# Queries packed two heads per column, and maximum-pass matmuls moved inside the attention step

## The chip, the cores and the metric
The kernel runs on all 8 cores of one Trainium2 chip as one program without communication between cores. A batch of two sequences is spread so that cores 0 to 3 (one die) hold the first sequence and cores 4 to 7 the second; within a die each core computes the first attention for all 1024 tokens of its sequence and the later layers for a quarter of the rows. The metric is the device time of the slowest core, in microseconds (us). A core has five engines, each with a program of its own: TensorE (PE, matmuls into the accumulation memory PSUM), VectorE (DVE), ScalarE (ACT), GpSimd (POOL) and SyncE (SP, which here issues all DMA transfers). They meet at semaphores.

## The reference
The input is 2 x 1024 x 128. Four layers follow one another; two of them cost the time:

```
x = x + attn_a(layernorm(x))                    # 16 heads of 8, relative bias, keys 0..1023
   scores = q k^T / sqrt(8) + rel_emb[h, i - j + L - 1];  softmax over keys;  out = p v
x = x + ffn(layernorm(x))                       # as written here it comes to y = LN(..) * ln_g + ln_b
x = x + attn_b(layernorm(x), ...)               # 16 heads of 8, causal, with an output projection
x = x + ffn(layernorm(x))
```

The index `i - j + L - 1` of the bias runs past the table's 511 entries for most pairs and is clamped there, so only the first four blocks of 128 queries meet a bias that varies ("far" blocks, `FAR = 4`); for the others it is a constant of the row, which the softmax drops.

## The kernel before
**Queries and keys.** Scores need more than bfloat16, so each of the 8 dimensions of a head is held as 6 rows of bfloat16 parts (`SLOTS = 6`, `ROWS = 48`), followed by 3 rows that carry the negated row maximum in three parts (`FULL_ROWS = 51`); 64 rows (`TILE`) are reserved per head. Keys `k2` hold two heads per column: the even head in partitions 0 to 63, the odd one in 64 to 127. Queries `q2` hold one head per column: the other head's 64 partitions are zeros, so that a matmul over all 128 partitions with the pair's keys gives this head's scores alone.

**Work units.** The attention runs over 16 groups n: `c = n // 4` is a chunk of 256 queries, `g = n % 4` a group of 4 heads. For a group there are

- 16 *score* units of the maximum pass (`make_score`, matmul at L628): 128 queries against 512 keys in one PSUM bank of the four `work` banks; VectorE reduces it to row maxima (L1079; L1086 where a far bias is added first);
- `combine`, the split of the maxima on GpSimd, `maxima` (L635) and a way through DRAM (L466, L471) which puts the negated maxima into the spare rows of `q2`;
- 16 *steps* (`step`, L648): keys block jb by 256 queries for heads r and r + 2, two matmuls of 256 columns (p = 0, 1) into one of three `ring` banks. In far blocks each of them is followed by three matmuls with the identity (L655) that add the bias parts. ScalarE takes the exponential of the bank (L877);
- one *weigh* after each second step (L673): four heads, each into 9 columns of the array at its own column strip, 256 columns of fp32. A weigh of block jb stands one block behind (`LAG = 1`).

Between steps also stand `turn` (L683) and, from the second chunk on, the normalisations and the second attention of the chunk before (`attend_b`: bscore L742, bT L752, bweigh L764 and so on).

**The order.** `program()` writes one list, and every engine walks it and does its own items. At each slot (one step) it puts the step first, then what is planned there: one score unit of group n + 1 (first six slots) or n + 2 (last ten), then the others; a weigh comes behind. Score units of groups 0 and 1 are ordered `kh, h, ib`, later ones `ib, h, kh`. A score unit waits for VectorE to release its bank; a step waits for the exponential three steps before.

**Start and transfers.** The rows of keys and queries are built for group 0 by matmuls (`akrows`, `aqrows`), and for the other groups written to DRAM (L429) and loaded again (L435, L442). The constant rows of both DRAM arrays are written from a tile of ones and one of zeros (L499). The zero halves of `q2` are written by VectorE for group 0 (L1221) and by ScalarE for the others (`zero_rest`, L827). SyncE issues all of it, in its one queue, with the bias tables (L450, L459).

## Time and profile before
| | |
|---|---|
| times of three runs | 395.18, 402.57, 394.33 us (median 395.18) |
| the profiled execution, span of its slowest core (core 0) | 394.3 us |
| spans of the other cores | 384.1 to 390.7 us |
| first step on core 0 | 49.75 us |
| main loop, 16 groups | 49.8 to 344.8 us |
| last chunk's second attention | 344.8 to 394.3 us |
| busy: PE, DVE, ACT, POOL | 334.0, 259.7, 227.0, 78.6 us |

The profile names no time of its own for the execution beside the span; the span of the slowest core, 394.3, is that of the run with 394.33 to the tenth, so nothing that matters lies around it. Busy time is the union of an engine's instructions. A matmul's row is longer than the time that it holds the array, since matmuls follow each other in a pipeline: the distance between two starts tells what one costs. An "x8" in a row of a timeline means that eight records were merged.

### The profile page before, as it was taken

What the parts mean: (1) busy time and instruction counts of PE and PEld (TensorE: products, weight loads), DVE (VectorE), ACT (ScalarE), POOL (GpSimd) and SP (SyncE); (2) the same over time, 40 slices, a digit from 0 to 9 for tenths busy, and PEclk for the clock granted to TensorE, in tenths of its full rate; (3) what the DMA queues carried; (4) which work ended last, traced back from release to release, by engine and by line L of the source; (5) the groups of instructions that cost most, each with busy time, mean ns of one, the idle gap of its engine ahead of it and who ended that gap; (6) DMA issues with size and microseconds to landing.
All of it is one profiled execution on the core that took longest, in us unless ns stands there. A gap on an engine that the chain in (4) does not pass through costs nothing.

```text
span 394.3 us, 8625 instructions; the slowest of 8 cores (384.1 to 394.3 us)
## 1 busy us (share of the span) xinstructions
PE 334.0 (85%) x3316; PEld 178.5 (45%) x3367; DVE 259.7 (66%) x646; ACT 227.0 (58%) x430; POOL 78.6 (20%) x175
## 2 busy tenths in 40 slices
PE   5872666989999998999997897999899599896882
PEld 2420423545555455555542443545454255444661
DVE  8784651656776897786679776787987323260873
ACT  8571041455564655677664675778567589604660
POOL 6531016040621123010114121011232100130001
PEclk9995686999999999999998998999999899999998
DMA  5686699495875956260000011000002100000000
GB/s 110 159 212 139 187 195 221 113 211 140 262 199 158 259 107 206 67 178 0 3 2 7 0 43 40 3 4 2 3 2 64 23 4 2 2 3 2 2 2 6
DMA packets 31321, 32.93 MB, mean 84 GB/s; under 512 B 2624, under 2 KB 25296, under 8 KB 31280
## 3 DMA queue, kind: packets, MB, share of 16 engines
q1 hardware_dynamic: 31280, 32.37, 32.6%
q8 instruction: 27, 0.44, 0.5%
q14 instruction: 14, 0.11, 0.1%
HBM read 27.15 MB, written 5.21 MB: 82 GB/s over the span
## 4 chain that ended last, share of the span: by engine, by line
PE 51%; DMA 14%; DVE 13%; SPq 8%; issue 6%; ACT 6%; POOL 1%; POOLq 0%; ACTq 0%; DVEq 0%
PE work L648 11%; PE work L673 10%; PE work L628 6%; DVE row_max L1079 5%; PE work L655 5%; PE work L752 4%; DMA m_rows<-mx_rows 4%; DMA k2b<-kb_rows 4%; PE work L789 4%; SPq L429 3%; SPq L478 3%; DMA hankel<-rel_f_rows 2%; PE work L764 2%; DMA k_rows<-parts 2%; PE work L742 2%
## 5 line engine op out<-in xcount | busy, mean ns | idle before, releaser
L877 ACT ACTIVATE probs<-work 128x512 f32<-128x512 f32 x256 | 146.1, 599 | 85.2 <-PE work L648 48.2
L1079 DVE TENSOR_REDUCE row_max<-work 128x1 f32<-128x512 f32 (+1 forms) x240 | 145.8, 633 | 60.8 <-PE work L628 47.1
L648 PE MATMUL work<-q,k 128*128 128x256 bf16 x512 | 109.5, 282 | 4.3 <-DMA q<-m_rows 2.7
L628 PE MATMUL work<-k,q 128*128 128x512 bf16 x215 | 84.6, 400 | 18.7 <-DMA q<-q_rows 7.2
L673 PE MATMUL work<-probs,v_aug 128*9 128x256 f32 x1024 | 81.6, 388 | 1.4 <-ACT probs L877 0.4
L648 PEld LDWEIGHTS work<-q,k 128*128 128x128 bf16 x512 | 42.0, 99 | 70.7 <-ACT probs L877 36.6
L1167 DVE TENSOR_REDUCE minus_bmax<-work 128x1 f32<-128x256 f32 (+3 forms) x32 | 26.0, 819 | 23.9 <-PE work L743 23.9
L655 PE MATMUL work<-hankel_p,ident_b 128*128 128x256 bf16 (+1 forms) x288 | 39.8, 257 | 0.0
L628 PEld LDWEIGHTS work<-k,q 128*128 128x128 bf16 x256 | 25.5, 100 | 31.6 <-issue 15.8
L1296 POOL TENSOR_TENSOR x<-x,att 128x64 f32<-128x64 f32 x16 | 5.1, 322 | 166.8 <-DVE att L1109 166.8
L1265 POOL TENSOR_TENSOR rstd<-var_eps,minus_half 128x2 f32<-128x2 f32 (+2 forms) x22 | 15.1, 688 | 93.8 <-DVE var_eps L1013 93.8
L1086 DVE CUSTOM_DVE_ANT_1 work<-work,hankel 128x512 f32<-128x512 f32 (+2 forms) x48 | 26.6, 561 | 9.5 <-DMA hankel<-rel_f_rows 8.7
L673 PEld LDWEIGHTS work<-probs,v_aug 128*9 128x9 f32 x1024 | 16.1, 88 | 33.9 <-issue 23.2
L655 PEld LDWEIGHTS work<-hankel_p,ident_b 128*128 128x128 bf16 x288 | 27.2, 99 | 4.8 <-issue 0.3
L947 ACT ACTIVATE xT<-work,minus_bmax 128x256 f32<-128x256 f32 (+3 forms) x16 | 12.7, 794 | 19.3 <-DVE minus_bmax L1167 17.9
L789 PE MATMUL work<-k2b 128*128 128x512 bf16 x68 | 17.8, 419 | 4.3 <-POOL k2b L1336 4.1
L742 PE MATMUL work<-k2b,q2b 128*128 128x512 bf16 (+1 forms) x41 | 13.1, 358 | 8.1 <-DMA k2b<-kb_rows 4.9
L947 ACT ACTIVATE xT_keys<-work,minus_bmax 128x256 f32<-128x256 f32 (+3 forms) x16 | 12.7, 794 | 4.5 <-DVE minus_bmax L1167 4.2
L752 PE MATMUL work<-ident,xT 128*128 128x128 f32 x80 | 11.7, 277 | 3.1 <-ACT xT_keys L947 1.8
L789 PEld LDWEIGHTS work<-k2b 128*128 128x128 bf16 x71 | 7.4, 106 | 13.9 <-POOL k2b L1336 4.1
L752 PE MATMUL work<-ident,xT_keys 128*128 128x128 f32 x80 | 11.5, 274 | 0.9 <-ACT xT L947 0.5
L752 PEld LDWEIGHTS work<-ident,xT 128*128 128x128 f32 x80 | 9.1, 141 | 5.5 <-ACT xT_keys L947 2.3
(146 smaller groups left out, 344.9 us busy)
## 6 DMA issues: line engine op xcount, KB each, us to landing
hankel_p<-rel_p_rows SPq DMA_DIRECT2D x8, 1536.0 KB, 10.7
hankel<-rel_f_rows SPq DMA_DIRECT2D x8, 1024.0 KB, 9.1
k<-k_rows SPq DMA_DIRECT2D x6, 256.0 KB, 4.6
q<-q_rows SPq DMA_DIRECT2D x8, 192.0 KB, 4.0
k_rows<-parts SPq DMA_DIRECT2D x6, 192.0 KB
q_rows<-parts SPq DMA_DIRECT2D x6, 192.0 KB, 7.5
kb_rows<-kq_parts SPq DMA_DIRECT2D x18, 64.0 KB, 2.1
k2b<-kb_rows SPq DMA_DIRECT2D x6, 192.0 KB, 3.8
```

Source lines behind the costliest of these rows:

```text
L628: end(nc.tensor.matmul(ps[:, :], q2[:, GH * g + h, q0:q0 + P], k2[:, 2 * g + h // 2, HALF * kh:HALF * (kh + 1)], start=True, stop=True))
L648: last = nc.tensor.matmul(dst, k2[:, 2 * g + p, P * jb:P * (jb + 1)], q2[:, GH * g + 2 * p + r, W * c:W * (c + 1)], start=True, stop=True)
L655: last = nc.tensor.matmul(dst[:, 0:P * blocks], ident_b[:, :], hankel_p[n % 2][:, 2 * p + r, part, P * first:P * (first + blocks)], start= ...
L673: last = nc.tensor.matmul(acc[32 * h:32 * h + VW, 0:W], v_aug[:, jb, GH * g + h, :], probs[at % BUFS][:, r, W * p:W * (p + 1)], start=(jb ...
L742: nc.tensor.matmul(ps[:, k0:k1], q2b[c % 2][:, p, :], k2b[:, p, k0:k1], start=True, stop=True)
L752: last = nc.tensor.transpose(ps[:, P * jb:P * (jb + 1)], probs_b[p % 2][:, P * jb:P * (jb + 1)], ident[:, :])
L789: nc.tensor.matmul(ring[i % RING][:, :], zeros[:, 0:P], zeros[:, 0:HALF], start=True, stop=True)
L877: nc.scalar.activation(probs[at % BUFS][:, r, :], ring[s % RING][:, :], ACT.Exp).then_inc(exp_made, 1)
L947: nc.scalar.activation(probs_b[p % 2][:, 0:keys], ps_of(unit)[:, 0:keys], ACT.Exp, bias=minus_bmax[:, c % 2, p:p + 1]).then_inc(unit_moved, 1)
L1079: last = nc.vector.tensor_reduce(maxima[:, kh:kh + 1], ps[:, 0:near], AX.X, ALU.max)
L1086: last = nc.vector.tensor_tensor_reduce(out=far, in0=far, in1=bias, scale=1.0, scalar=LOWEST, op0=ALU.add, op1=ALU.max, accum_out=maxima[: ...
L1167: nc.vector.tensor_reduce(minus_bmax[:, c % 2, p:p + 1], ps_of(unit)[:, 0:W * (c + 1)], AX.X, ALU.max, negate=True).then_inc(bmax_made, 1)
```

## The change
`q2` now holds two heads per column like `k2`, and nothing is zero. A score matmul reads the 48 rows of its own head (partitions 0 to 47 or 64 to 111), a step's matmul the 51 rows of its own, so both use one half of the array's rows. In a step the two matmuls come first and the bias matmuls afterwards, three for both halves of the bank instead of three for each; the second one no longer clears the bank's state (`start=(p == 0)`). A score unit that follows a step in the list is issued inside it, between p = 0 and p = 1 (`between`), and the score units of groups 2 and up are ordered so that the one inside an even-head step is of an odd head and the other way round. The zeroing on VectorE and ScalarE goes, `aqrows` is moved by one instruction, one transfer of 3 rows of ones takes the place of four of 16 rows each, and loads of keys and queries bring 51 and 48 rows a head instead of 64.

```diff
@@ -91,7 +91,12 @@
     if n < 2:
 
         return [("score", n, ib, h, kh) for kh in range(2) for h in range(GH) for ib in range(CB)]
-    return [("score", n, ib, h, kh) for ib in range(CB) for h in range(GH) for kh in range(2)]
+    return [("score", n, ib, 2 * p + 1 - r, kh) for ib in range(CB) for p in range(2) for kh in range(2) for r in range(2)]
+
+
+def first_far(n):
+
+    return next(unit for unit in score_units(n) if unit[4] == 1)
 
 
 def early(n):
...
         vB = sb("vB", [P, NB, H, VW])
-        q2 = sb("q2", [P, H, T], BF16)
+        q2 = sb("q2", [P, PAIRS, T], BF16)
         k2 = sb("k2", [P, PAIRS, T], BF16)
...
@@ -432,14 +435,15 @@
                 sp.wait_ge(rows_stored["k"], 16 * SLOTS)
                 src = k_rows[g].rearrange("(q r) s t -> r s q t", r=2)
                 for r in range(2):
-                    sp.dma_start(k2[TILE * r:TILE * (r + 1), 2 * g:2 * g + 2, :], src[r]).then_inc(rows_loaded[g], 16)
+                    sp.dma_start(k2[TILE * r:TILE * r + FULL_ROWS, 2 * g:2 * g + 2, :], src[r][0:FULL_ROWS])\
+                      .then_inc(rows_loaded[g], 16)
 
             def load_q(g, piece, done):
                 sp.wait_ge(rows_stored[piece], 16 * SLOTS)
                 src = q_rows[g].rearrange("(q r) s t -> r s q t", r=2)
                 t = PIECES[piece]
                 for r in range(2):
-                    sp.dma_start(q2[TILE * r:TILE * (r + 1), GH * g + r:GH * (g + 1):2, t], src[r][:, :, t])\
+                    sp.dma_start(q2[TILE * r:TILE * r + ROWS, 2 * g:2 * g + 2, t], src[r][0:ROWS, :, t])\
                       .then_inc(done, 16)
 
             def load_bias(n):
...
-                    sp.dma_start(q2[64 * r + ROWS:64 * r + FULL_ROWS, GH * g + r:GH * (g + 1):2, W * c:W * (c + 1)],
+                    sp.dma_start(q2[64 * r + ROWS:64 * r + FULL_ROWS, 2 * g:2 * g + 2, W * c:W * (c + 1)],
                                  m_rows[n, :, r].rearrange("a p b t -> a p (b t)")).then_inc(mx_loaded, 16)
 
             def store_kb(c):
...
-            for i, (rows, const) in enumerate(((k_rows, ones), (q_rows, zeros))):
-                sp.wait_ge(ones_made, i + 1)
-                for half in range(2):
-                    sp.dma_start(rows[2 * half:2 * half + 2, :, ROWS:TILE].rearrange("g h i t -> (g h) i t"), const)\
-                      .then_inc(ones_stored, 16)
+            sp.wait_ge(ones_made, 1)
+            sp.dma_start(k_rows[:, :, ROWS:FULL_ROWS].rearrange("g h i t -> (g h) i t"), ones[0:H * (FULL_ROWS - ROWS)])\
+              .then_inc(ones_stored, 16)
             sp.wait_ge(rel_f_stored, 16)
             load_bias(0)
             store_rows("k", ("k0", "k1"), 1, slice(0, T))
             store_rows("q0", ("q0",), 1, PIECES["q0"])
             sp.wait_ge(rel_split, 2)
             sp.dma_start(rel_p_rows, rel_p[:, :, :]).then_inc(rel_p_stored, 16)
-            sp.wait_ge(ones_stored, 64)
+            sp.wait_ge(ones_stored, 16)
             load_k(1)
             load_q(1, "q0", rows_loaded[1])
             load_bias(1)
...
                     wait_taken(pe, ("aqrows",))
-                    pe.wait_ge(first_zeroed, 2)
                 elif 0 < n < GROUPS and unit == score_units(n)[0]:
                     pe.wait_ge(rows_loaded[g], 64)
-                    pe.wait_ge(rest_zeroed, 2)
                 elif c == 1 and unit == score_units(n)[0]:
                     pe.wait_ge(later_loaded[g], 32)
                 q0 = W * c + P * ib
-                end(nc.tensor.matmul(ps[:, :], q2[:, GH * g + h, q0:q0 + P],
-                                     k2[:, 2 * g + h // 2, HALF * kh:HALF * (kh + 1)], start=True, stop=True))
+                rows = slice(TILE * (h % 2), TILE * (h % 2) + ROWS)
+                end(nc.tensor.matmul(ps[:, :], q2[rows, 2 * g + h // 2, q0:q0 + P],
+                                     k2[rows, 2 * g + h // 2, HALF * kh:HALF * (kh + 1)], start=True, stop=True))
 
             def make_maxima(unit):
                 n = unit[1]
...
@@ -642,19 +643,23 @@
                     pe.wait_ge(mx_loaded, 32 * (n + 1))
                 if s >= RING:
                     pe.wait_ge(exp_made, s - RING + 1)
+                rows = slice(TILE * r, TILE * r + FULL_ROWS)
+                dst = ring[s % RING].rearrange("k (p q) -> k p q", p=2)
+                for p in range(2):
+                    if p and between:
+                        make_score(between)
+                    last = nc.tensor.matmul(dst[:, p], k2[rows, 2 * g + p, P * jb:P * (jb + 1)],
+                                            q2[rows, 2 * g + p, W * c:W * (c + 1)], start=(p == 0), stop=True,
+                                            skip_group_check=True)
                 far = far_blocks(c, jb)
-                for p in range(2):
-                    dst = ring[s % RING][:, W * p:W * (p + 1)]
-                    last = nc.tensor.matmul(dst, k2[:, 2 * g + p, P * jb:P * (jb + 1)],
-                                            q2[:, GH * g + 2 * p + r, W * c:W * (c + 1)], start=True, stop=True)
-                    if far:
-                        if jb == NB - FAR + CB * c and r == 0 and p == 0:
-                            pe.wait_ge(hankel_p_loaded[n % 2], 16 * loads_of(n))
-                        first, blocks = far
-                        for part in range(3):
-                            last = nc.tensor.matmul(dst[:, 0:P * blocks], ident_b[:, :],
-                                                    hankel_p[n % 2][:, 2 * p + r, part, P * first:P * (first + blocks)],
-                                                    start=False, stop=True, skip_group_check=True)
+                if far:
+                    if jb == NB - FAR + CB * c and r == 0:
+                        pe.wait_ge(hankel_p_loaded[n % 2], 16 * loads_of(n))
+                    first, blocks = far
+                    for part in range(3):
+                        last = nc.tensor.matmul(dst[:, :, 0:P * blocks], ident_b[:, :],
+                                                hankel_p[n % 2][:, r:GH:2, part, P * first:P * (first + blocks)],
+                                                start=False, stop=True, skip_group_check=True)
                 last.then_inc(score_made, 1)
 
             def weigh(n, jb):
...
                     "qrows": make_rows, "bscore": make_bscore, "bT": make_bT, "bweigh": make_bweigh,
                     "bturn": make_bturn, "battT": make_battT, "project": make_project}
-            for item in PROGRAM:
+            for before, item, after in zip((None,) + PROGRAM, PROGRAM, PROGRAM[1:] + (("end",),)):
                 if item[0] == "step":
-                    step(*item[1:])
+                    step(*item[1:], after if after[0] == "score" else None)
                 elif item[0] == "weigh":
                     weigh(*item[1:])
                 elif item[0] == "warm":
                     warm(item[1])
-                elif item[0] in make:
+                elif item[0] in make and not (item[0] == "score" and before[0] == "step"):
                     make[item[0]](item)
 
         @block.scalar
...
                                      scale=SCALE).then_inc(unit_moved, 1)
-
-            def zero_rest(r):
-
-                other = slice(TILE * (1 - r), TILE * (2 - r))
-                act.wait_ge(ones_made, 2)
...
                 wait_made(act, unit)
-                for r in range(2):
-                    rows = slice(TILE * r, TILE * (r + 1))
-                    last = nc.scalar.activation(q2[rows, r:GH:2, 0:W],
-                                                ps_of(unit)[rows, :].rearrange("p (q t) -> p q t", q=2), ACT.Copy)
-                last.then_inc(unit_moved, 1)
+                nc.scalar.activation(q2[:, 0:2, 0:W], ps_of(unit).rearrange("p (q t) -> p q t", q=2), ACT.Copy)\
+                  .then_inc(unit_moved, 1)
 
...
                     cast(*item[1:])
-                    if item[1:] == ("q1", 1):
-                        zero_rest(1)
                 elif item[0] == "split":
                     if item[1] == CH - 1:
...
                 if near < HALF:
-                    if block == CB * c and h == 0:
+                    if unit == first_far(n):
                         dve.wait_ge(hankel_loaded[n % 2], 16 * loads_of(n))
                     far = ps[:, near:HALF].rearrange("q (b f) -> q b f", f=P)
                     table = hankel[n % 2][:, h]
...
-            for r in range(2):
-                other = slice(TILE * (1 - r), TILE * (2 - r))
-                nc.vector.memset(q2[other, r:GH:2, :], 0.0).then_inc(first_zeroed, 1)
             nc.vector.memset(acc[:, :], 0.0).then_inc(dve_consts, 1)
             nc.vector.memset(row_max[:, :, :, :], LOWEST)
             for item in PROGRAM:
```

**TensorE, a step pair without bias in group 1** (work is a PSUM bank; L648 are step matmuls, L628 score matmuls, L673 weighs). Before:

```order
L673 MATMUL work<-probs,v_aug 9x256 x4
L648 MATMUL work<-q,k 128x256 x2
L628 MATMUL work<-k,q 128x512
L648 MATMUL work<-q,k 128x256 x2
L628 MATMUL work<-k,q 128x512
L673 MATMUL work<-probs,v_aug 9x256 x4
```

In the changed kernel (L651 step, L629 score, L678 weigh):

```order
L678 MATMUL work<-probs,v_aug 9x256 x4
L651 MATMUL work<-q,k 128x256
L629 MATMUL work<-k,q 128x512
L651 MATMUL work<-q,k 128x256 x2
L629 MATMUL work<-k,q 128x512
L651 MATMUL work<-q,k 128x256
L678 MATMUL work<-probs,v_aug 9x256 x4
```

Each score matmul now stands between the two of its step; the count is the same.

**TensorE, a step pair with bias on both blocks, in the same group.** Before (L655 adds the bias):

```order
L648 MATMUL work<-q,k 128x256
L655 MATMUL work<-hankel_p,ident_b 128x256 x3
L628 MATMUL work<-k,q 128x512
L648 MATMUL work<-q,k 128x256
L655 MATMUL work<-hankel_p,ident_b 128x256 x3
L648 MATMUL work<-q,k 128x256
L655 MATMUL work<-hankel_p,ident_b 128x256 x3
L628 MATMUL work<-k,q 128x512
L673 MATMUL work<-probs,v_aug 9x256 x4
```

In the changed kernel (L660 adds the bias):

```order
L651 MATMUL work<-q,k 128x256
L629 MATMUL work<-k,q 128x512
L651 MATMUL work<-q,k 128x256
L660 MATMUL work<-hankel_p,ident_b 128x512 x3
L651 MATMUL work<-q,k 128x256
L629 MATMUL work<-k,q 128x512
L651 MATMUL work<-q,k 128x256
L660 MATMUL work<-hankel_p,ident_b 128x512 x3
L678 MATMUL work<-probs,v_aug 9x256 x4
```

The six bias matmuls of a step became three of twice the columns, behind both step matmuls and the score.

**SyncE's queue at the start**, from the store of the bias table (probs holds it) to the row stores. Before:

```order
L494 DMA rel_f_rows<-probs 16x640
L499 DMA k_rows<-k2b 8x16x1024 x2
L499 DMA q_rows<-k2b 8x16x1024 x2
L450 DMA hankel<-rel_f_rows 128x4x512
L429 DMA k_rows<-parts 12x8x1024 x6
L429 DMA q_rows<-parts 12x8x256 x6
```

In the changed kernel:

```order
L498 DMA rel_f_rows<-probs 16x640
L501 DMA k_rows<-k2b 16x3x1024
L454 DMA hankel<-rel_f_rows 128x4x512
L432 DMA k_rows<-parts 12x8x1024 x6
L432 DMA q_rows<-parts 12x8x256 x6
```

Three of four constant stores are gone; all others stand in the same order.

## Rows read from the trace of the kernel before

**Rows 1.** The slowest core of the profiled execution.
```profile
core 0: 394.3 us, clock 0.948
```

**Rows 2.** Windows by stage, core 0: busy us (instructions) of each engine, granted clock.
```profile
core 0: us, PE busy (x) PEld busy (x) DVE busy (x) ACT busy (x) POOL busy (x), PEclk, DMA share, GB/s
49.80:98.00 48.20, 39.37 (x329) 20.85 (x336) 25.37 (x70) 20.73 (x39) 12.31 (x27) 0.89 0.77 178
98.00:132.50 34.50, 34.18 (x321) 19.15 (x327) 24.23 (x71) 19.29 (x38) 10.21 (x15) 1.00 0.76 201
132.50:147.50 15.00, 14.58 (x138) 7.27 (x140) 14.45 (x57) 9.50 (x20) 4.27 (x10) 1.00 0.68 185
147.50:202.10 54.60, 52.36 (x554) 29.36 (x563) 39.19 (x94) 36.81 (x83) 6.72 (x22) 1.00 0.29 84
202.10:218.30 16.20, 14.12 (x114) 5.45 (x116) 15.57 (x50) 9.52 (x19) 5.46 (x12) 0.89 0.02 6
218.30:271.00 52.70, 49.19 (x486) 24.62 (x493) 38.88 (x68) 37.19 (x78) 6.72 (x22) 0.97 0.07 17
271.00:288.20 17.20, 15.64 (x191) 7.71 (x193) 15.88 (x46) 11.43 (x26) 4.28 (x10) 1.00 0.01 2
288.20:304.10 15.90, 15.64 (x157) 8.34 (x159) 12.82 (x29) 11.68 (x27) 5.12 (x12) 1.00 0.12 29
304.10:344.80 40.70, 33.30 (x461) 17.65 (x463) 13.86 (x29) 29.80 (x55) 2.56 (x9) 0.96 0.06 12
```

**Rows 3.** Groups by line and shape: busy, mean ns, idle.
```profile
L648 PE MATMUL work<-q,k 128*128 128x256 bf16 x512 | 109.5, 282 | 4.3 <-DMA q<-m_rows 2.7 <-issue 0.4
```

**Rows 4.** TensorE in order of time as group 2 begins: start us, length us.
```profile
96.41 0.38 PE L648 MATMUL work<-q,k 128*128 128x256 bf16 x2
96.62 0.38 PE L628 MATMUL work<-k,q 128*128 128x512 bf16 x1
96.93 0.62 PE L673 MATMUL work<-probs,v_aug 128*9 128x256 f32 x8
97.48 0.83 PE L648 MATMUL work<-q,k 128*128 128x256 bf16 x4
```

**Rows 5.** Order of time around one maxima transpose.
```profile
208.97 0.22 PE L635 MATMUL work<-ident_b,mx_parts 128*24 128x128 bf16 x1 [1.79 <-POOL mx_parts L1290]
...
209.12 0.39 PE L628 MATMUL work<-k,q 128*128 128x512 bf16 x1
```

**Rows 6.** VectorE and ScalarE back to back: start, length.
```profile
22.79 4.88 DVE L1079 TENSOR_REDUCE row_max<-work 128x1 f32<-128x512 f32 x8 [0.38 <-PE work L628]
...
96.39 1.09 ACT L877 ACTIVATE probs<-work 128x512 f32<-128x512 f32 x2 [0.49 <-PE work L648]
```

**Rows 7.** Chain of waits, pieces up to the first step: start us, us.
```profile
22.66 8.71 DMA k_rows<-parts
...
40.40 6.40 DMA m_rows<-mx_rows
...
49.75 0.61 PE work L648 x2
```

**Rows 8.** SyncE's queue in order of time: start, issuing time.
```profile
11.34 1.39 SPq L499 DMA_DIRECT2D k_rows<-k2b  x2
...
14.86 1.51 SPq L450 DMA_DIRECT2D hankel<-rel_f_rows  x1
16.49 6.92 SPq L429 DMA_DIRECT2D k_rows<-parts  x6
```

**Rows 9.** Window of the row stores.
```profile
18.00:30.00 12.00, 9.43 (x37) 3.36 (x36) 9.18 (x21) 8.70 (x8) 3.28 (x2) 0.97 0.88 222
```

**Rows 10.** Zeroing on ScalarE and VectorE, and ScalarE's next work.
```profile
4.60 5.32 ACT L827 ACTIVATE q<-k2b 64x6144 bf16<-64x6144 bf16 x1
10.96 0.60 ACT L813 ACTIVATE xT<-work 128x512 f32<-128x512 f32 x1 [1.04 <-PE work L561]
...
1.93 0.91 DVE L1221 MEMSET q<- 64x1024 uint32 x1 [0.27 <-issue]
```

More of the change, by code:

```diff
@@ L180, in attend_b @@
     return out
-PROGRAM = program()
+PROGRAM = tuple(program())
 ON_SCALAR = ("maxima", "xT", "q", "aqrows", "yT", "kqv", "qrows", "bscore", "bweigh", "battT")
@@ L321, in layers @@
         flip_made = sem("flip_made")
-        first_zeroed = sem("first_zeroed")
-        rest_zeroed = sem("rest_zeroed")
         ones_made = sem("ones_made")
@@ L635, in make_maxima, with step @@
                 end(nc.tensor.matmul(ps[0:24, 0:P], mx_parts[:, n % 2], ident_b[:, :], start=True, stop=True))
-            def step(n, jb, r):
+            def step(n, jb, r, between):
                 c, g = n // GROUPS, n % GROUPS
@@ L821, in move_q @@
                                      scale=SCALE).then_inc(unit_moved, 1)
-            def zero_rest(r):
-                other = slice(TILE * (1 - r), TILE * (2 - r))
-                act.wait_ge(ones_made, 2)
-                nc.scalar.activation(q2[other, GH + r::2, :], zeros[other, :].unsqueeze(1).broadcast_to([TILE, 6, T]),
-                                     ACT.Copy).then_inc(rest_zeroed, 1)
             def place_slots():
@@ L969, in _ @@
             place_slots()
-            zero_rest(0)
             move = {"maxima": move_maxima, "akrows": move_akrows, "aqrows": move_aqrows, "xT": move_xT, "q": move_q, "yT": move_yT, "kqv": move_kqv, "krows": move_krows,
@@ L1375, in later_constants @@
                 elif n == 3:
-                    pool.wait_ge(ones_stored, 64)
-                    pool.wait_ge(rest_zeroed, 2)
+                    pool.wait_ge(ones_stored, 16)
                     wait_made(pool, score_units(1)[0])
```

## The prediction
> **What bounds the kernel now.** I read the cores first: the slowest, core 0, spans 394.3 us [rows 1]. The sum below is made against core 0's 394.3; the median of the three runs, 395.18, is 0.9 above it. Then the windows by stage [rows 2]: in groups 2 and 3 (98.0 to 132.5) TensorE is busy 34.18 of 34.50 us, VectorE 24.23, ScalarE 19.29. TensorE is the bound there, also in groups 5 to 7, 9 to 11 and 13. In groups 4, 8 and 12, where a chunk's normalisations fall on VectorE, that engine is busy 14.45 of 15.00, 15.57 of 16.20 and 15.88 of 17.20: little can be won. Groups 0 and 1 carry a DMA share of 0.77 and run at a mean clock of 0.89. Third, the order of time on TensorE [rows 4]: a step's two matmuls start at 96.41 and the score at 96.62, 0.21 later although each lasts 0.28 [rows 3], so they are pipelined and 256 columns cost 0.108 us; the 512 columns of a score cost 0.216 by the same measure. But the weigh starts 0.31 after the score (96.62 to 96.93). The 0.094 on top appears where the array goes from full width to 9-column strips. Going back costs the like: a 24-column matmul with 128 moving columns starts at 208.97 and the next score at 209.12, 0.15 instead of 0.054 [rows 5]. So **each change of the tile's shape costs about 0.095 us**, in both directions.
>
> **What the change does on TensorE.** Two terms of opposite sign, both counted in the order of instructions.
>
> *Overlap.* In 212 steps a score of one half of the rows stands between two step matmuls of the other half. No row shows two row halves at work together. The nearest are the column strips: a weigh's eight records (four strips, two each) run from 96.93 to 97.48, 0.55 us in all, while each record lasts 0.38 or more and two in sequence already need 0.43; so four strips did work at once [rows 4]. By that row the halves overlap fully and a step with its score costs 0.216 instead of 0.432; the other end is no overlap, saving 0. I take full overlap, nearest in kind: 212 x 0.216 = **-45.8 us**. The Trainium skill, page "TensorE: Matmul & The Clock Gate", section on packing, reports four row tiles at 3.07 times one, not 4; if two halves lost the same share, an estimate by that page is -32 instead of -46, and no run here shows it yet.
>
> *Changes of shape.* Step and score matmuls have a half-row shape now; bias matmuls, transposes and the second attention keep the full one, weighs the strips. Neighbouring matmuls of different shape go from 325 pairs to 491: 166 more. The groups get, 0 to 15: 13, 14, 14, 14, 8, 11, 17, 14, 2, 7, 10, 8, 4, 7, 15, 8 more (they sum to 166). At 0.095 each, **+15.8 us**. Below, such a change could cost nothing (no row has a change of rows alone); above, the whole pipeline of 0.282 - 0.108 = 0.17 [rows 3, 4], +28. I take the measured 0.095, nearest in kind. The Trainium skill, page "TensorEngine Tiling (Array Packing)", section Key Properties, says that a change of tiling mode, unlike a change of tile, drains the engine; it speaks against this change, and the trace agrees as far as strips go, with 0.094. By that rule the rows' change costs too.
>
> *Bias.* Six matmuls of 256 columns become three of 512: the same columns, nothing gained, since a weight load hides behind the matmul before.
>
> Net -30.0 us, by groups (0.216 per overlapped score, less 0.095 per change of shape; 13 overlapped in group 0, 15 in each of 1 to 13, 4 in group 14, none in 15).
>
> **What other engines take back.** VectorE reduces a score in 0.61 us back to back [rows 6], so 1.22 for two, more with a bias; ScalarE takes 1.09 for two exponentials. A pair of steps without bias takes TensorE 2 x 0.432 + 0.094 + 0.55 = 1.51 us before and would take 2 x 0.216 + 0.094 + 0.55 = 1.08 now. VectorE then sets about 1.3. From each stage's gain I take back what exceeds VectorE's room [rows 2]:
>
> - groups 0 and 1: -3.5, back 2.0 (transfers at a share of 0.77 stay);
> - 2 and 3: -3.8, back 1.0 (VectorE's 1.3 in 8 unbiased pairs against 1.08, half buffered by the four banks);
> - 4: -2.5, back 2.2 (14.45 of 15.00 busy);
> - 5 to 7: -5.7, back 1.2;
> - 8: -3.1, back 2.7;
> - 9 to 11: -7.3, back 1.3 (38.88 us of VectorE, 37.19 of ScalarE in 52.7 - 6);
> - 12: -2.9, back 2.0;
> - 13: -2.6, back 0.6;
> - 14 and 15: +1.3, with hardly a score left to overlap.
>
> Back in all 13.0, so the loop gives -17.0. The weighs, one behind each two steps, are untouched.
>
> **The added wait.** A score waits for VectorE to release its bank. It now waits inside the step, with the step's second matmul, its bias matmuls and so ScalarE's exponential behind it. Before, the step was complete by then. While VectorE has room this costs nothing; in groups 4, 8 and 12 it is in the amounts taken back.
>
> **The start.** The first step's chain is DMA: the row stores land at 31.37 (22.66 + 8.71), the maxima's store needs 6.40 behind other transfers, the first step comes at 49.75 [rows 7]. The 12 us of the row stores run at a DMA share of 0.88 [rows 9]. Four constant stores of 256 KB become one of 96 KB: 0.93 MB less ahead of them; at the 222 GB/s of that window 4.2 us. SyncE is free 2.6 us earlier (three of four issues between 11.34 and 14.86), but the stores also wait for ScalarE's casts, which bounds the gain from below by some 1 us [rows 8]. Both: I take 4.0, nearer to the bytes since the window is full, and 0.5 for the smaller loads of group 1: **-4.5 us**. ScalarE's two zeroings of 5.3 us and VectorE's two of 0.9 cost nothing: behind the first of ScalarE's, which ends at 9.92, its next work waits 1.04 us for TensorE [rows 10], and the second stands behind the last casts, ahead of maxima that come only after the loads. The copy of one instruction less, 0.6 us, saves no more than that ahead of maxima which then wait for transfers anyway. The tail after 344.8 is not touched.
>
> **Sum.** 394.3 - 17.0 - 4.5 = 372.8; I forecast **373 us** as the median.
>
> **Rivals.**
> 1. *The halves do not overlap* (slower). If the array takes one stream of moving columns, or a half waits for the other's end, the term of 45.8 is gone and the 166 changes of shape stay: 394.3 + 15.8 - 4.5, less about 1 absorbed in VectorE's groups, = 404.6. Its point of decision: 15.8 - 4.5 - 1 = 10.3 is 0.22 of 45.8, so with less than 0.22 of the full overlap the kernel is slower than before. Against it: the strips at work together [rows 4]. For: no row of halves. Chance 0.12.
> 2. *A change of rows alone costs nothing.* The 15.8 fall away, VectorE takes back about 6 of them: 363. Chance 0.13.
> 3. *VectorE sets the pace, through the wait in the step, or the clock drops.* If every unbiased pair keeps 1.4 us, some 9 us of the gain go: 382. The granted clock fell to 0.89 in groups 0 and 1 and in group 8, after pauses [rows 2]; a TensorE with more pauses may see more of that, each such stretch costing half its work. Against: it was 1.00 in group 12 with TensorE busy 15.64 of 17.20. Chance 0.18.
> 4. The forecast, 366 to 379 by its own bounds: 0.57.
>
> **Range and chances.** 358 to 392: it takes in cases 2 to 4 and leaves out the first and the far tails. What a measurement can tell from no change is about 2%, or 387.3 to 403.1. Faster: 0.57 + 0.13 + most of the third, less what I can't name, 0.79. Same 0.10 (the worst of case 3, half overlap, part of case 1). Slower 0.11.
>
> **What would show it.** Overlap: in the order of time, a score's start a few hundredths after the step's first matmul, and the next step's first about 0.22 to 0.24 after this one's; if 0.43, case 1. Shape: 0.09 between half-row matmuls and bias matmuls beyond their columns; 0 means case 2. VectorE: groups 4, 8 and 12 keep 15.0, 16.2 and about 16.5 us, groups 2 and 3 go from 17.3 to about 15.9 each. Start: the first step near 45.3 on core 0. Groups 14 and 15 get longer by some 0.6 each. The forecast is wrong first of all if the halves run one after the other.

## The result: 3.6% slower, and what the profile after shows

The changed kernel takes 410.92 us (median of four runs, 406.21 to 414.3) against 394.75 for the kernel before beside it: a ratio of **1.036, 95% interval 1.027 to 1.046**. The forecast was 373, the range 358 to 392. The sum said 17 us out of the loop and 4.5 out of the start; the kernel got 16 us longer. (In the experiments below a median may contain disturbed runs; the ratios leave these out and are what I compare.)

The page of the profiled execution after, with the granted clock and the DMA share in 40 slices:

```profile
span 403.7 us, 8358 instructions; the slowest of 8 cores (390.4 to 403.7 us)
PE 330.8 (82%) x3209; PEld 136.8 (34%) x3223; DVE 255.2 (63%) x644; ACT 215.4 (53%) x427; POOL 78.6 (19%) x175
PEclk9985656998799997959996996899999569999997
DMA  5749596685766954360000011000003000000000
```

And the clock's row of the kernel before:

```profile
PEclk9995686999999999999998998999999899999998
```

Before, the clock dips in the start and hardly again; after, each dip of before is deeper and longer, and there are new ones. By cores (spans, mean granted clock):

```profile
core 0: 403.7 us, clock 0.875
core 1: 400.1 us, clock 0.870
core 2: 392.6 us, clock 0.889
...
core 7: 390.4 us, clock 0.889
```

The granted clock has two levels here, 2.4 GHz (1.0) and 1.2 GHz (0.5), so a mean of 0.875 over 403.7 us is 2 x 0.125 x 403.7 = 101 us at 1.2 GHz; before it was 2 x 0.052 x 394.3 = 41 us [rows 1]. All eight cores show it.

**The array did what was forecast.** TensorE in order of time late in group 1, in steps with bias, on core 5, which is at 2.4 GHz there (start, length):

```profile
97.09 0.28 PE L651 MATMUL work<-q,k 51*128 51x256 bf16 x1
97.09 0.39 PE L629 MATMUL work<-k,q 48*128 48x512 bf16 x1
97.21 0.27 PE L651 MATMUL work<-q,k 51*128 51x256 bf16 x1
97.41 0.82 PE L660 MATMUL work<-hankel_p,ident_b 128*128 128x512 bf16 x3
98.17 0.28 PE L651 MATMUL work<-q,k 51*128 51x256 bf16 x1
```

The score (L629) starts with the step's first matmul (L651), where it came 0.21 later and held the array for 0.216 [rows 4]. The second step matmul comes 0.12 behind the first, the bias matmul 0.20 behind that: 0.108 for its columns and 0.09 for the change of shape. Three matmuls with 0.432 us of columns take 0.32 - 0.09 = 0.23.

**The clock and the transfers did not.** Windows of core 0: groups 0 and 1; 2 and 3; 4; 5 to 7; and 8:

```profile
46.30:98.10 51.80, 37.81 (x290) 10.93 (x288) 26.70 (x74) 20.32 (x39) 12.31 (x27) 0.80 0.71 157
98.10:132.60 34.50, 33.99 (x278) 10.49 (x278) 23.89 (x71) 19.07 (x38) 10.21 (x15) 0.90 0.74 174
132.60:148.70 16.10, 12.73 (x127) 4.35 (x127) 15.48 (x59) 9.41 (x20) 4.27 (x10) 1.00 0.70 192
148.70:207.40 58.70, 54.55 (x516) 20.70 (x520) 37.42 (x90) 36.41 (x82) 6.73 (x22) 0.85 0.29 80
207.40:224.00 16.60, 13.52 (x124) 4.05 (x116) 15.49 (x51) 9.45 (x19) 5.46 (x12) 0.79 0.02 5
```

Against [rows 2]: groups 0 and 1 take 51.8 us instead of 48.2 at a clock of 0.80 instead of 0.89, 5 to 7 take 58.7 instead of 54.6 at 0.85 instead of 1.00. TensorE also waits more for transfers. Its longest waits from 20 to 85 us on core 0, after, and in the kernel before (us in total, times, longest):

```profile
PE work L629 <- DMA q<-q_rows: 17.0, 3, 9.9
```
```profile
PE work L628 <- DMA q<-q_rows: 7.2, 1, 7.2
```

The chain of waits has these transfers as single pieces, from issue to landing (start, us):

```profile
27.54 9.56 DMA q<-q_rows
...
48.39 13.95 DMA q<-q_rows
...
72.76 8.67 DMA q<-q_rows
```

Group 2's last query load is issued at 48.39 and lands at 62.34. It has only 48 KB. So there are two suspects, the loads and the clock. The first four expectations below weigh other theories under letters: their theory A is that matmuls of half the rows keep the clock low after a pause, their theory B that the wait inside the step, or longer pauses, cost the time. The loads became a suspect only with e5.

### The profile page after: what moved, and what is told of

It reads as the page before. It is cut to its first block, busy times and chain, and to the rows that moved or that the text cites. A ratio compares the mean times of both kernels' runs of the same rounds, so it can differ in the third digit from the quotient of the medians.

```text
span 403.7 us, 8358 instructions; the slowest of 8 cores (390.4 to 403.7 us)
## 1 busy us (share of the span) xinstructions
PE 330.8 (82%) x3209; PEld 136.8 (34%) x3223; DVE 255.2 (63%) x644; ACT 215.4 (53%) x427; POOL 78.6 (19%) x175
## 4 chain that ended last, share of the span: by engine, by line
PE 46%; DMA 20%; DVE 11%; ACT 8%; SPq 8%; issue 5%; POOL 1%; POOLq 0%; ACTq 0%; DVEq 0%
PE work L678 10%; DMA q<-q_rows 8%; PE work L651 7%; DMA m_rows<-mx_rows 6%; PE work L757 5%; DVE row_max L1071 5%; PE work L660 5%; PE work L629 4%; PE work L794 4%; DMA k2b<-kb_rows 3%; ACT probs L872 3%; SPq L482 2%; SPq L432 2%; PE work L747 2%; PE work L769 2%
## 5 line engine op out<-in xcount | busy, mean ns | idle before, releaser
L629 PE MATMUL work<-k,q 48*128 48x512 bf16 x256 | 97.3, 424 | 23.1 <-DMA q<-q_rows 17.0
L651 PE MATMUL work<-q,k 51*128 51x256 bf16 x512 | 99.6, 294 | 3.8 <-DMA q<-m_rows 3.7
L678 PE MATMUL work<-probs,v_aug 128*9 128x256 f32 x1024 | 89.1, 420 | 4.3 <-ACT outT L879 2.6
L651 PEld LDWEIGHTS work<-q,k 51*128 51x128 bf16 x512 | 29.2, 97 | 85.4 <-issue 41.2
L629 PEld LDWEIGHTS work<-k,q 48*128 48x128 bf16 x256 | 23.7, 96 | 37.4 <-issue 17.6
L660 PE MATMUL work<-hankel_p,ident_b 128*128 128x512 bf16 (+1 forms) x144 | 35.4, 357 | 0.0
L1254 POOL TENSOR_TENSOR rstd<-var_eps,minus_half 128x2 f32<-128x2 f32 (+2 forms) x22 | 15.1, 688 | 92.1 <-DVE var_eps L1005 91.5
L678 PEld LDWEIGHTS work<-probs,v_aug 128*9 128x9 f32 x1024 | 16.6, 89 | 37.3 <-issue 20.0
L757 PE MATMUL work<-ident,xT 128*128 128x128 f32 x80 | 14.1, 315 | 1.9 <-ACT xT_keys L942 1.2
L660 PEld LDWEIGHTS work<-hankel_p,ident_b 128*128 128x128 bf16 x144 | 10.4, 100 | 15.2 <-issue 11.0
L757 PE MATMUL work<-ident,xT_keys 128*128 128x128 f32 x80 | 13.0, 297 | 0.9 <-ACT xT L942 0.5
L748 PE MATMUL work<-mask,ident_b 128*128 128x256 bf16 x32 | 10.1, 314 | 4.3 <-DMA k2b<-kb_rows 3.7
```

The source lines that it names most:

```text
L629: end(nc.tensor.matmul(ps[:, :], q2[rows, 2 * g + h // 2, q0:q0 + P], k2[rows, 2 * g + h // 2, HALF * kh:HALF * (kh + 1)], start=True, sto ...
L651: last = nc.tensor.matmul(dst[:, p], k2[rows, 2 * g + p, P * jb:P * (jb + 1)], q2[rows, 2 * g + p, W * c:W * (c + 1)], start=(p == 0), sto ...
L660: last = nc.tensor.matmul(dst[:, :, 0:P * blocks], ident_b[:, :], hankel_p[n % 2][:, r:GH:2, part, P * first:P * (first + blocks)], start= ...
L678: last = nc.tensor.matmul(acc[32 * h:32 * h + VW, 0:W], v_aug[:, jb, GH * g + h, :], probs[at % BUFS][:, r, W * p:W * (p + 1)], start=(jb ...
L757: last = nc.tensor.transpose(ps[:, P * jb:P * (jb + 1)], probs_b[p % 2][:, P * jb:P * (jb + 1)], ident[:, :])
```

## Experiments

**e1: the new order with full rows.** The changed kernel's order, with the score inside the step and the merged bias matmuls, but queries zero-padded to full rows and all loads as before:

```diff
-                rows = slice(TILE * r, TILE * r + FULL_ROWS)
...
-                    last = nc.tensor.matmul(dst[:, p], k2[rows, 2 * g + p, P * jb:P * (jb + 1)],
-                                            q2[rows, 2 * g + p, W * c:W * (c + 1)], start=(p == 0), stop=True,
+                    last = nc.tensor.matmul(dst[:, p], k2[:, 2 * g + p, P * jb:P * (jb + 1)],
+                                            q2[:, GH * g + 2 * p + r, W * c:W * (c + 1)], start=(p == 0), stop=True,
```

> The order of the changed kernel (score inside the step, bias behind both), but queries one head per column with zero halves and matmuls over all 128 rows, as before. Theory A (half-row matmuls make the granted clock come back later after a pause): no overlap, but fewer changes of shape too and low-clock time back near the 43 us of before (103 in the changed kernel, core 0), so 390 to 398 us. Theory B (the wait inside the step or the longer pauses cost the time): the wait is still inside the step, so 400 us or more.

Measured: ratio 0.997 (0.991 to 1.003), mean clocks 0.952 to 0.964, as in the kernel before (0.946 to 0.967). At the old pace of the array the wait for a bank inside the step, with everything behind it, costs nothing that can be measured, nor does the order. What slows the kernel belongs to the half rows, to the faster loop that they make, or to the new loads.

**e2: half rows, the score behind the step.**

```diff
-                    if p and between:
-                        make_score(between)
...
-                    step(*item[1:], after if after[0] == "score" else None)
+                    step(*item[1:], None)
```

> The changed kernel with each score matmul behind its step instead of inside, half rows kept. Both theories: part of the overlap stays (a score next to the other half's step), groups 2 and 3 at full clock between 15.8 and 17.5 us. Theory A: the low-clock time stays near 100 us or grows, 405 to 415 us. Theory B: the wait inside the step is gone, so below the changed kernel's 411, near 395.

Measured: 1.052 (1.038 to 1.066), median 419.8 us, above both theories' figures; mean clocks 0.855 to 0.885. Core 1, group 0 and then groups 2 and 3:

```profile
44.80:82.00 37.20, 28.72 (x151) 7.16 (x149) 15.65 (x43) 10.76 (x21) 8.07 (x9) 0.59 0.66 154
99.60:134.80 35.20, 34.76 (x280) 11.47 (x278) 23.62 (x71) 19.07 (x38) 10.21 (x15) 1.00 0.67 168
```

Groups 2 and 3 are at 2.4 GHz, TensorE is as busy as in the kernel before (34.18 of 34.50 there [rows 2]), and they take 17.6 us each instead of 15.8: the overlap inside the step is worth 1.8 us a group. But group 0 runs at 0.59, and the mean clocks are no higher than the changed kernel's (0.870 to 0.889). So it does not take an array that the overlap leaves idler to get the low clock.

**e3: fillers.** The changed kernel with full-row matmuls (identity by identity, 512 columns, never read) ahead of the waits at which TensorE pauses:

```diff
+FILL_LOAD = {1: 22, 2: 30, 3: 4}
+FILL_MAXIMA = {4: 6, 8: 8, 12: 6}
+FILL_STEP = {0: 6, 2: 4, 3: 4, 4: 6}
+FILL_B = (10, 12, 10, 0)
...
+                for _ in range(times):
+                    nc.tensor.matmul(ps[:, 0:HALF], ident_b[:, :], ident_b[:, :].unsqueeze(1).broadcast_to([P, 4, P]),
+                                     start=True, stop=True)
```

> The changed kernel with full-row identity matmuls issued into the bank of the waiting unit just before its wait (22, 30, 4 ahead of the first score of groups 1 to 3; 6 to 12 ahead of the other transfers' and maxima's waits). Nothing waits for less. Theory A: the clock stays up or comes back at once, low-clock time falls to about 50 us and the time to 375 to 385 us, as predicted for the changed kernel. Theory B: the pauses are as long as before, 405 us or more.

Measured: 1.026 (1.014 to 1.038), median 407.9 us, mean clocks 0.912 to 0.940. The clock came more than halfway back, the time by a third at most: the interval overlaps the changed kernel's (1.027 to 1.046). Theory A's 375 to 385 us are missed, and theory B's 405 or more would fit. Two reasons are in the trace: I had put fillers where they cost more than they gave (group 3 grew from 15.8 to 18.5 us, group 7 from 16.9 to 18.7), and groups 0 and 1 still took 48 to 55 us, waiting for loads.

**e4: the clock by itself.** A kernel of nothing but streams of matmuls, each after a pause of about 10 us; the reference's computation is left out. Phases in order: full rows x60; one half x60; both halves alternating x60 each; steps, scores and weighs in the kernel's pattern in full rows x16, the same in half rows x16; steps and weighs in full rows x20, in half rows x20; one half again; full again.

```diff
+            def stream(kind):
+                if kind == "full":
+                    return mm(every, 4, HALF)
+                if kind == "half":
+                    return mm(low, 4, HALF)
+                if kind == "halves":
+                    mm(low, 4, HALF)
+                    return mm(high, 5, HALF)
```

> No attention, only streams of matmuls, each after a pause of ScalarE work of 10 us (output is the input's first rows): full rows; lower half; both halves alternating; the loop's pair (steps, scores, weigh) with full rows and with halves; the pair without scores with full rows and with halves; lower half; full rows again. Theory A: with full rows the clock is back in the first 7 us of a stream, with the half-row pair and the half-row steps it stays low for longer, perhaps for the whole stream. Theory B: all streams get it back alike.

Windows of the nine phases, core 0 (us, PE busy, PEld, DVE, ACT, POOL, then the granted clock):

```profile
14.17:29.24 15.07, 15.01 (x59) 6.22 (x60) 0.00 (x0) 0.00 (x0) 0.00 (x0) 1.00 0.00 0
38.79:64.57 25.78, 25.78 (x60) 8.71 (x60) 0.00 (x0) 0.00 (x0) 0.00 (x0) 0.50 0.00 1
74.12:89.94 15.82, 15.82 (x120) 6.22 (x120) 0.00 (x0) 0.00 (x0) 0.00 (x0) 0.83 0.00 1
99.49:125.81 26.32, 25.94 (x220) 10.46 (x224) 0.00 (x0) 0.00 (x0) 0.00 (x0) 0.92 0.00 1
135.38:155.41 20.03, 20.02 (x224) 7.15 (x224) 0.00 (x0) 0.00 (x0) 0.00 (x0) 0.86 0.01 2
164.99:188.40 23.41, 23.41 (x240) 8.85 (x240) 0.00 (x0) 0.00 (x0) 0.00 (x0) 0.93 0.01 1
197.98:217.53 19.55, 19.55 (x240) 4.80 (x240) 0.00 (x0) 0.00 (x0) 0.00 (x0) 0.88 0.01 2
227.11:252.89 25.78, 25.78 (x60) 8.71 (x60) 0.00 (x0) 0.00 (x0) 0.00 (x0) 0.50 0.00 0
262.83:277.97 15.14, 15.08 (x58) 6.28 (x58) 0.00 (x0) 0.00 (x0) 0.00 (x0) 0.85 0.01 1
```

Matmuls of **one half alone, back to back and 100% busy, stay at 1.2 GHz for all of their 25.8 us**, both times; the same count of full-row ones takes 15.1, also in the last phase, right after the second stream of one half. (The 1.00 of the first row is not to be relied on: the first matmuls of that phase start 0.43 us apart and the later ones 0.216, and it is as long as the last phase with its 0.85.) With both halves at work, or half-row steps with full-height weighs between, the clock rises as with full rows, a little later: the time at 1.2 GHz, twice the missing share of a phase, is 4.7 to 5.6 us against 3.3 to 4.5. (The third phase also shows the overlap: 120 half-row matmuls in 15.82 us, 5.4 us of them at 1.2 GHz.) So a half-row matmul without its partner does less to lift the clock than its busy time says.

Theory A is borne out for one half alone and missed for the pattern of the loop, in which the clock came back within 6 us, even without the scores, when no step has a partner. In the kernel it stays low for longer, as in group 0 of e2: 0.59 over 37.2 us makes 30 us at 1.2 GHz. There and where it dips later, in groups 5 and 6, 9 and 10, 14, TensorE works in short bursts between waits. That half-row matmuls without a partner hold the clock down in just these places is my reading; no run takes a burst by itself.

**e5: the key load put back.** 64 rows per half again. With it go back the constant rows that such a load brings along: two stores of 16 rows a head in place of one of 3. All else is the changed kernel.

```diff
-                    sp.dma_start(k2[TILE * r:TILE * r + FULL_ROWS, 2 * g:2 * g + 2, :], src[r][0:FULL_ROWS])\
-                      .then_inc(rows_loaded[g], 16)
+                    sp.dma_start(k2[TILE * r:TILE * (r + 1), 2 * g:2 * g + 2, :], src[r]).then_inc(rows_loaded[g], 16)
```

> One part of the change is undone: each head's key rows go back to 64 (48 numbers, then 16 rows of ones), so a key load writes 64 rows of a half again, not 51. The matmuls, their order and the query loads are the changed kernel's. Theory of the loads: the 51-row key load lies on few of the DMA engines, and the query load behind it lands late (57 to 62 us for group 2's, from the first engine to the last, where the kernel before has it inside 1 us). With 64 rows all engines are used alike; more bytes, but group 2's rows land at 58 to 60 us, and groups 0 and 1 together take 47 to 50 us where the changed kernel took 52 to 54. Median 404 to 408, ratio to the kernel before 1.02 to 1.035. Rival, that the late landing is the clock's doing (the granting phase of group 0 being slow): landing stays at 62, ratio stays at 1.035.

Measured: **1.006 (1.001 to 1.011)**, better than I expected (1.02 to 1.035): the key loads held some five sixths of the whole loss (1.036 to 1.006; by the two intervals between 2 and 4% of the time). Groups 0 and 1, in which the loads stand, take 42 to 49 us over the cores, where the changed kernel took 52 to 56. TensorE's wait for the query loads on core 0 falls from 17.0 to 7.7 us:

```profile
PE work L629 <- DMA q<-q_rows: 7.7, 2, 4.4
```

The mean clocks are 0.885 to 0.913, hardly above the changed kernel's. The rival, a late landing by the clock's doing, is out.

What the 51 rows do is seen in the transfer view after the issue of group 3's two key loads (core 0, 71.5 to 77.5 us, slices of 0.15), and below it the same place in e6 (62.5 to 68.5):

```profile
DMA  0000000011210121126423141235569999956999
GB/s 0 0 0 0 0 10 0 7 17 17 31 27 27 55 55 41 55 72 72 75 61 89 58 92 72 85 99 147 147 191 342 311 382 246 150 109 177 287 232 164
...
k<-k_rows SPq DMA_DIRECT2D x2, 204.0 KB
```
```profile
DMA  0000000854699899999899979997999999999997
GB/s 0 0 3 10 10 17 0 123 123 82 246 396 355 260 259 273 239 225 198 103 188 143 154 174 256 229 249 253 311 324 287 259 314 273 287 218 314 273 191 191
...
k<-k_rows SPq DMA_DIRECT2D x2, 192.0 KB, 3.2
```

With 51 rows, mostly 0.1 to 0.4 of the sixteen engines work, for some 2 us at 41 to 92 GB/s (slices 14 to 26), and the query loads wait behind; with 48, nearly all do, mostly at 200 to 300. The Trainium skill, page "DMA: Bandwidth & Descriptors", section "Why a DMA increments its semaphore by 16 and not by 1", says that a load runs on the largest number of engines, up to 16, that divides the outermost count of its source and of its destination: 3 for 51 rows, 16 for 48 and 64. By that rule 3 of 16 engines, a share of 0.19, carry each load of 204 KB; the trace agrees, as far as shares of mostly 0.1 to 0.4 can tell.

**e6: even and small.** Key loads of 48 rows; the three rows of ones loaded once, early.

```diff
-                    sp.dma_start(k2[TILE * r:TILE * r + FULL_ROWS, 2 * g:2 * g + 2, :], src[r][0:FULL_ROWS])\
+                    sp.dma_start(k2[TILE * r:TILE * r + ROWS, 2 * g:2 * g + 2, :], src[r][0:ROWS])\
...
+            sp.wait_ge(ones_stored, 16)
+            for r in range(2):
+                sp.dma_start(k2[TILE * r + ROWS:TILE * r + FULL_ROWS, 2:PAIRS, :],
+                             k_rows[1:].rearrange("g (q r) s t -> r s (g q) t", r=2)[r][ROWS:FULL_ROWS])\
+                  .then_inc(ones_loaded, 16)
```

> The changed kernel with its key loads of 48 rows, which 16 engines share evenly, and the three rows of ones of the later groups loaded once, early. Fewer bytes than either kernel. Theory of the loads: group 2's rows land at 57 to 58 us, groups 0 and 1 take 46 to 50 us; 2 to 4 us better than the 64-row form if bytes still count, median 402 to 406, ratio 1.015 to 1.03. The clock stays low in the same stretches (mean 0.87 to 0.90), so it remains slower than the kernel before. Rival: with the loads mended the kernel is at least as fast as before (ratio under 1.0), and the clock's part was small.

Measured: 1.006 (0.999 to 1.013), where I had expected 1.015 to 1.03, and the rival said under 1.0. It keeps the changed kernel's single store of constant rows, so that store had no part in the loss that can be measured. On core 0 the first step comes at 40.7 us (46.3 in the changed kernel, 49.8 before [rows 7]) and the wait for query loads is 3.0. Against e5 the intervals do not tell them apart; the saved bytes show in core 0's start (40.7 against 43.1) and not in the median. With the loads mended the clock remains, and core 2 shows what it hides: groups 2 and 3 at 2.4 GHz, but 0.912 over the whole.

```profile
core 0: 378.8 us, clock 0.897
...
core 2: 375.3 us, clock 0.912
...
core 5: 392.8 us, clock 0.885
```
```profile
81.50:113.10 31.60, 31.07 (x280) 10.15 (x278) 23.33 (x71) 19.01 (x37) 10.21 (x15) 1.00 0.67 215
```

**e7: even loads and fillers**, placed by the pauses in the trace, and **e8: the kernel before with the same fillers.**

```diff
+FILL_LOAD = {1: 20, 2: 14}
+FILL_MAXIMA = {5: 3, 9: 10}
+FILL_STEP = {0: 6}
+FILL_B = (10, 10, 10, 0)
```

> The even loads of the run before it in this list, and full-row filler matmuls (identity by identity, 512 columns, results never read) ahead of the waits at which TensorE pauses: 20 and 14 ahead of the loads of groups 1 and 2, 6 ahead of step 0, 3 and 10 ahead of the maxima turned for groups 5 and 9, 10 ahead of each chunk's first row scores in the second part. Theory of clock and loads together: the clock is back at 0.93 to 0.95 and little is paid for the fillers: 385 to 392, ratio 0.98 to 0.99; each mended alone (fillers 407.9 in an earlier run) leaves the other's cost. Rival, something else costs 10 us or more: ratio stays over 1.01.

> The kernel before with the same fillers at the same waits. Its clock was already high (0.95) with 43 us of 1.2 GHz on the slowest core, and its pauses are the same. If fillers help whatever the rows, it gains as the changed kernel does, 385 to 390. My theory, that only matmuls of one row half leave the clock low after these pauses: it gains little, 388 to 396, ratio 0.985 to 1.0, since it has recovered within 3 to 7 us of each pause.

Measured: e7 **0.987 (0.978 to 0.995)**, e8 **0.997 (0.992 to 1.001)**. The same fillers raise the mean clock in both (e7 0.929 to 0.959, e8 0.975 to 0.985), but the kernel before has next to nothing to gain by it, since its clock recovered soon after each pause. With half rows they are worth 2% (e6 1.006 to e7 0.987, measured side by side), and most of it lies where e6's clock was low: group 10 falls from 21.6 to 18.6 us and group 14 from 28.9 to 23.7 (medians of the cores). So the low clock cost the changed kernel time. It is tied to the half rows: e1 has the same order in full rows and the clock of the kernel before, and e5 and e6 keep the low clock with mended loads.

**e9: fillers cut to the pauses**, and **e10: none before group 9's maxima but for the second part's rows.** e7's 20 fillers ahead of group 1 had put the first step at 45.7 to 47.6 us.

```diff
-FILL_LOAD = {1: 20, 2: 14}
-FILL_MAXIMA = {5: 3, 9: 10}
-FILL_STEP = {0: 6}
-FILL_B = (10, 10, 10, 0)
+FILL_LOAD = {1: 2, 2: 5}
+FILL_MAXIMA = {0: 5, 5: 2, 9: 10}
+FILL_STEP = {0: 2}
+FILL_B = (6, 12, 10, 0)
+FILL_YT = 4
```

`FILL_YT` puts four ahead of a chunk's normalised keys.

> The even loads with the fillers cut to the length of each pause: in the run with even loads and 20 fillers ahead of group 1's scores the first step began at 45.7 to 47.6 us, without fillers at 40.7 to 46.2, so those 20 cost up to 5 us at 1.2 GHz. Now 2 and 5 ahead of the loads of groups 1 and 2, 5 and 2 ahead of step 0 maxima's and group 5's, 10 ahead of group 9's, 2 ahead of step 0, 6, 12 and 10 ahead of the row scores of the second part, and 4 ahead of each chunk's normalised keys. If fillers help by the clock alone and cost only where longer than the pause: first step at 41 to 45, clock 0.93 to 0.96, median 382 to 390, ratio 0.965 to 0.985. Rival, the start needs the long fillers to bring the clock up and they paid for themselves: 389 to 394 again.

> The same with no filler before group 9's maxima, but for the second part's row scores and normalised keys: the start is as with even loads alone (first step 41 to 46 us), its clock stays low for 30 us there. Theory: the rest of the kernel gains 5 to 8 us over even loads alone: median 386 to 393, ratio 0.97 to 0.99, and against the tuned run it is 1 to 4 us slower by the start's clock. Rival: the clock of the start is where all of the gain lay, and this stays at 395 to 398.

Measured: e9 388.45 us, **0.976 (0.968 to 0.985): 2.4% faster than the kernel before**; e10 0.985 (0.979 to 0.992). e10 is between e6 and e9: the later fillers bring about 2% and the early ones about 1%, though the intervals of e9 and e10 overlap. The rival for e10, that all of the gain lay in the start, is out. e9's, that the start needed its long fillers, would have given 389 to 394 us and is not borne out, but the intervals of e7 and e9 overlap too. The profiled run was the longest of e9's five (399.06 us, the others 387.3 to 390.1). In it the first step comes at 41.3 to 48.2 us, and cores 0 and 4 are the ends:

```profile
core 0: 371.1 us, clock 0.963
...
core 4: 397.3 us, clock 0.913
```

Core 0 is where the forecast wanted all of them; the slowest core sets the time. In the other four runs the cores span 372.7 to 388.2 us at clocks of 0.921 to 0.954.

## Why the prediction was wrong, by its own steps

**Overlap, -45.8: right.** A step with its score takes 0.23 us where it took 0.432: about 0.2 x 212 = -43. The case of no overlap (404.6) is refuted, though the result is near its number. The Trainium skill's page "TensorE: Matmul & The Clock Gate", section on packing, has 3.07 for four row tiles, an estimate of -32 by that page for this term; such a loss does not show for two halves.

**Changes of shape, 166 at 0.095: right**, 0.09 both ways; the case in which they are free is refuted. The rule of the Trainium skill's page "TensorEngine Tiling (Array Packing)", section Key Properties, that a change of tiling mode drains the engine, held for rows as for strips.

**Bias, nothing; the added wait, nothing: right at the old pace of the array** (e1, 0.997). No run has the wait by itself at the new pace.

**VectorE's share: right in kind, 2 to 3 us too kind.** To read the groups with little low clock in them, I take for each the smallest time over the eight cores (from one copy of the weighed sums by ScalarE, `outT`, to the next): groups 2 and 3 go from 17.3 to 15.8 (15.9 forecast), 4 from 14.9 to 14.3 (15.0), 8 from 16.2 to 16.0 (16.2), 12 from 17.2 to 16.5 (16.5), 15 from 16.6 to 16.9 (+0.6). But 5 to 7 gain 2.7, not 4.5, and 13 gains 1.5, not 2.0. Over twelve groups (all but 0, 1, 10 and 14, in which every core is disturbed) 203.0 us become 191.9: -11.1 where the sum had -14.3. Some 1 us of that is not VectorE's: in group 6 no core of the changed kernel was below 17.9 us, and one of e6 was at 16.8. That the rest is VectorE's is argued from its busy time, no run tests it.

**The start, -4.5: the half that counted failed.** The first step did come 3.5 us earlier on core 0 (49.8 to 46.3), though only 1.0 to 2.2 on cores 1, 3, 5 and 7; that the smaller constants did it was not tested by itself. But the sum booked "the smaller loads of group 1" at 0.5 us gained, by bytes. Their cost was not the bytes: 51 rows lie on a few of the sixteen engines. Measured, this term is 1.036 to 1.006, some **12 us of loss** (8 to 16 by the intervals) where the sum had a gain. The diff shows the 51, and the sum never asked how a row count is shared out. No row of the trace before has such a load, so it should have had bounds from both sides like the other unknowns; it got one figure with a gain's sign.

**The clock: named, and priced far too low.** The third rival said that the clock may drop "after pauses" and gave it 382 and 0.18. It priced VectorE's pace at 9 us and the clock at nothing of its own. Measured: 41 us at 1.2 GHz became 101 on core 0, and fillers that touch nothing else bring 2 to 3% (e6 1.006 to e7 0.987 and e9 0.976), some **8 to 12 us**. The argument against, that the clock was 1.00 in group 12 with 15.64 of 17.20 us busy [rows 2], was read from full-row matmuls and did not carry over to half rows (e4, e8).

So 373, with 12 for the loads, 12 for the clock that fillers recover and 3 for VectorE, makes 400. The other 10 or so are **not settled**. It is known where to look. In e7, with even loads and fillers, the median core takes 54.6 us for groups 5 to 7, as in the kernel before, and 51.2 for groups 9 to 11, where the kernel before takes 51.1; the sum had gains of 4.5 and 6.0 there. Clock is a part of it only, as core 3 shows in groups 5 to 7:

```profile
134.71:187.80 53.09, 51.08 (x540) 20.60 (x538) 38.85 (x96) 36.40 (x84) 6.73 (x22) 1.00 0.32 87
```

At 2.4 GHz throughout it gains 1.5 of the 4.5 us. The fillers have a price there too: group 9 takes the median core 17.8 us in e7 and 15.6 in e6. The spread over the cores does not explain it: the slowest core is 10 to 14 us behind the fastest in four of e9's five runs, about as in the kernel before (394.3 against 384.1). A version without any low clock was not reached. How the two causes add is not settled either: early loads may also shorten the pauses after which the clock is low.

## What to carry to other kernels

Matmuls on two row halves did run together at full rate here, and a change between half and full rows cost 0.09 us at 2.4 GHz; both can be counted from the order of instructions. But before packing rows, see what runs alone: matmuls of one half without a partner left the clock low after a pause (e4), and full-row work put into the pauses brought time back (e7, e9). Pairing them or shortening the pauses should help as well, but no run shows it. A busy share or a clock measured with full rows did not carry over to half rows. And look at a transfer's outermost count, not only at its bytes: a smaller load with 51 rows cost more than larger ones with 64, and 48 was as good as 64.

## What the hardware showed that I had not expected

- One row half alone at 1.2 GHz for 25.8 us of unbroken matmuls, twice in one run, where as many full-row ones after the same pause took 15.1 us at a mean of 0.85 (e4).
- Loads of 204 KB in 51 rows: 41 to 92 GB/s with mostly 0.1 to 0.4 of the engines, against mostly 200 to 300 GB/s, other loads included, with 192 KB in 48 rows (the changed kernel, e6); a 48 KB query load behind such a pair took 13.95 us from issue to landing.
- Full-row fillers that raise the mean clock from 0.95 to 0.98 in a kernel without changing its time (e8, 0.997).
